# Each matmul of a convolution issued as two matmuls of 64 weight columns

## Chip, cores and metric

The kernel runs on one core of a Trainium2 chip. The metric is the device time in microseconds of one execution on that core; a time of a kernel is the median of its runs.

## The reference

The input `x` has 8 images of 8 channels and 1024 x 1024 pixels in float32. Two layers follow each other. In each, the layer's input is normalized in 4 groups of 2 channels over a whole image, goes through a 3x3 convolution with 8 input and 8 output channels and a padding of one, gets a bias, and is added to the layer's input.

```python
def _gn(v, G=4, eps=1e-5):
    B_, C_, H_, W_ = v.shape
    g = v.reshape(B_, G, C_ // G, H_, W_)
    m = jnp.mean(g, axis=(2, 3, 4), keepdims=True)
    s = jnp.var(g, axis=(2, 3, 4), keepdims=True)
    return ((g - m) / jnp.sqrt(s + eps)).reshape(v.shape)
...
x = x + _L0_conv_ref(_gn(x), L0_conv_weight, L0_conv_bias)
x = x + _L1_conv_ref(_gn(x), L1_conv_weight, L1_conv_bias)
```

## The kernel before

**Tiles.** A tile is 16 image rows of all 8 channels, laid on the 128 partitions as (row, channel), with the 1024 pixels of a row in the free dimension. It gives 14 output rows, so an image has 74 tiles, and the two layers of eight images have 1184. The last tile of an image (`edge == "bottom"`) has few rows, and its three products are stacked into one with 96 partitions.

**The convolution as matmuls.** The weights are spread into banded 128 x 128 matrices, one for each of the three horizontal taps `kw`. The vertical taps and the channels lie in the band. For precision weights and data are split into two float16 parts, `w_high`, `w_low` and `high`, `low`, and three products are summed: `w_high` x `high`, `w_low` x `high`, `w_high` x `low`. In `convolve` (line 497 on) a tile thus takes 3 products x 3 taps x 2 halves of a row = 18 matmuls at line 514, each with 128 weight columns and 512 moving columns, and each with a weight load of its own. They sum into `conv`, one PSUM bank for each half of a row, two sets of banks for alternate tiles. The last one of a tile raises `conv_done`.

**Around them.** SP loads tiles into `x_in` (layer 0 from `x`, layer 1 from the internal `y`, or from `y_cache`, which keeps the last 22 tiles of layer 0 in the core) and 16-row pieces of a coming image into `chunks` (lines 334 and 402). ACT normalizes a tile to `x_hat` (line 463), adds the bias to the residual `resid` (line 443) and rounds to `high` (line 469). DVE computes `low` = `x_hat` - `high` (line 308; POOL does it in the first phase), evacuates `conv` with scale and residual into `y_out` or `y_cache` (line 661), and takes the moments of `y` (line 686) and of `chunks` (lines 580 and 581). POOL issues the stores (lines 739 and 747). Groups of tiny float32 matmuls into `stat` (lines 479 to 494) share the statistics between partitions; there are four groups for each image.

**Order of the work.** Every engine walks the same list of tiles, which is written out by hand. `walk_first` does layer 0 of the first image. `walk_middle` alternates tiles of layer 1 of one image with tiles of layer 0 of the next; it stands in a hardware loop over images (`eng.Fori(1, B - 1)`, line 196, six rounds) and once more behind it. `walk_last` does layer 1 of the last image. Inside, four tiles form the body of shorter hardware loops (line 155). Counted in the program's text, the first walk has 30 tile bodies, the body of the loop over images 40, its copy behind the loop 36 and the last walk 18. A tile waits on PE for `high`, for the evacuation of the tile two before it (`y_ready`), and ahead of the third product for `low`.

Of the kernel before, what the change touches and what calls it, by code (L numbers as in the profile page):

```python
# [35 lines left out]
P = 128  # L36
# [4 lines left out]
TAPS = 3  # L41
BANK = 512
# [16 lines left out]
def conv_preact_program(nc, x, weight0, weight1, bias0, bias1, avg_x, avg_y, avg_y_last,  # L59
# [134 lines left out]
    def walk(eng, do):  # L194
        walk_first(eng, do)
        with eng.Fori(1, B - 1) as b:
            walk_middle(eng, do, b, True)
        walk_middle(eng, do, B - 1, False)
        walk_last(eng, do)

    def number(k):
        return 4 * k.q + k.slot

    def after(k, back):

        if isinstance(k.q, int) and 4 * k.q + k.slot - back < 0:
            return None
        return 4 * k.q + (k.slot - back + 1)

    def y_image(k, stage):  # L210

        if k.layer == 1:
            return k.image + 1
        return k.image - (stage > 0)
# [9 lines left out]
    with ExitStack() as ctx:  # L224
# [42 lines left out]
        conv = ctx.enter_context(nc.psum_tensor("conv", [P, 2, HALVES, BANK], F32))  # L267
# [205 lines left out]
        @block.tensor  # L473
        def _(pe):
            def sum_mean(l, image):

                pe.wait_ge(chain[l], image * (KX, KY)[l] + 1 + l)
                if l == 0:
                    pe.matmul(stat[0][:, 0:1], avg_x_sb[:, :], mv[0][:, 0:1], start=True,
                              stop=True).then_inc(mean_summed[0], 1)  # L480
                else:
                    pe.matmul(stat[1][:, 0:1], avg_y_sb[:, :], mv[1][:, 0:1], start=True, stop=False)
                    pe.matmul(stat[1][:, 0:1], avg_y_last_sb[:, :], mv_last[:, 0:1], start=False,
                              stop=True).then_inc(mean_summed[1], 1)

            def sum_var(l, image):

                pe.wait_ge(chain[l], image * (KX, KY)[l] + 3 + 3 * l)
                if l == 0:
                    pe.matmul(stat[0][:, 2:4], avg_x_sb[:, :], mv[0][:, :], start=True,  # L490
                              stop=True).then_inc(var_summed[0], 1)
                else:
                    pe.matmul(stat[1][:, 2:4], avg_y_sb[:, :], mv[1][:, :], start=True, stop=False)
                    pe.matmul(stat[1][:, 2:4], avg_y_last_sb[:, :], mv_last[:, :], start=False,
                              stop=True).then_inc(var_summed[1], 1)

            def convolve(k):
                l, ps = k.layer, k.slot % 2
                pe.wait_ge(high_ready, number(k) + 1)

                if (done := after(k, 2)) is not None:
                    pe.wait_ge(y_ready, done)
                if k.edge == "bottom":

                    products = ((w_last, high, STACK * LAST_K),)
                    pe.wait_ge(low_ready, number(k) + 1)
                else:
                    products = ((w_high, high, P), (w_low, high, P), (w_high, low, P))
                for part, (w, v, kk) in enumerate(products):
                    if part == 2:  # L510
                        pe.wait_ge(low_ready, number(k) + 1)
                    for kw in range(TAPS):
                        for half in range(HALVES):
                            last = pe.matmul(  # L514
                                conv[:, ps, half, :], w[0:kk, l, kw, :],
                                v[0:kk, k.slot, half * BANK + kw:half * BANK + kw + BANK],
                                start=(part == 0 and kw == 0),
                                stop=(part == len(products) - 1 and kw == TAPS - 1))
                last.then_inc(conv_done, 1)
                if k.x_stage == 1:  # L520
                    sum_mean(0, k.image + 1 if l == 0 else k.image + 2)
                if k.x_stage == 2:
                    sum_var(0, k.image + 1 if l == 0 else k.image + 2)
                for stage in k.y_stage:
                    if stage == 1:
                        sum_mean(1, y_image(k, stage))
                    if stage == 2:
                        sum_var(1, y_image(k, stage))

            pe.wait_ge(consts_loaded, 16 * (2 * ROWS_IN + 4))  # L530
            sum_mean(0, 0)
            sum_var(0, 0)
            pe.wait_ge(stack_ready, 1)
            walk(pe, convolve)

        @block.vector
# [264 lines left out]
```

## Time and profile before

| | before |
|---|---|
| median of 3 runs | 5256.83 us (5240.13 to 5261.06) |
| span of the profiled execution | 5264.5 us |
| PE, matmuls | 4727.6 us (90%), 21216 |
| PE, weight loads | 2051.1 us (39%), 21216 |
| DVE | 4204.9 us (80%) |
| ACT | 3780.4 us (72%) |
| POOL | 814.5 us (15%) |
| mean traffic with HBM | 239 GB/s |

The profiled execution's own time is not given apart from its span; the span is 7.7 us above the median of the runs and 3.4 us above the longest of them. Busy time is the time in which an engine has at least one instruction in work. Matmuls overlap one another, so the mean duration of one times their number is more than PE's busy time. Weight loads are listed as an engine of their own (PEld), since they overlap matmuls. Line numbers are those of the kernel before.

### The profile page before, as it was taken

The numbers are of one execution on the slowest core, as the hardware profiler recorded it, in microseconds if no ns is written. First come the engines' busy times: TensorE is split into PE (matmuls) and PEld (weight loads), VectorE is DVE, ScalarE is ACT, GpSimd is POOL, SyncE is SP. The second block draws the span as 40 slices with busy tenths as digits, with TensorE's granted clock in tenths as the row PEclk, the third lists the DMA queues.
The fourth block names the chain that finished last, engine by engine and source line by source line (L and its number), as shares of the span: only waits on it lengthen the run. The fifth ranks groups of instructions, "written<-read, shape, count | busy, mean of one in ns | idle before, by whom it ended". The sixth has DMA issues, their size and how long they took to land.

```text
span 5264.5 us, 79098 instructions
## 1 busy us (share of the span) xinstructions
PE 4727.6 (90%) x21216; PEld 2051.1 (39%) x21216; DVE 4204.9 (80%) x4828; ACT 3780.4 (72%) x3581; POOL 814.5 (15%) x1264
## 2 busy tenths in 40 slices
PE   0688998899988998999989899988998889999999
PEld 0233433334333443334433344333443334444444
DVE  5788887788878887778977788778887778777765
ACT  0567866777766777677767677676776678888786
POOL 0454111111111111111111111111111111111111
PEclk9999999999999999999999999999999999999999
DMA  9997788778887788877888778887788876687577
GB/s 231 277 326 195 240 264 270 236 207 243 272 272 235 206 246 273 271 227 208 251 271 270 231 204 254 269 265 229 212 255 276 256 229 188 215 253 217 152 222 218
DMA packets 369552, 1268.17 MB, mean 241 GB/s; under 512 B 59752, under 2 KB 60136, under 8 KB 369512
## 3 DMA queue, kind: packets, MB, share of 16 engines
q1 hardware_dynamic: 221944, 802.27, 53.7%
q0 software_dynamic: 144128, 465.17, 25.7%
q10 hardware_dynamic: 3440, 0.27, 0.1%
q8 instruction: 18, 0.29, 0.0%
q14 instruction: 22, 0.18, 0.0%
HBM read 796.39 MB, written 459.54 MB: 239 GB/s over the span
## 4 chain that ended last, share of the span: by engine, by line
PE 36%; DMA 28%; DVE 12%; issue 11%; ACT 7%; SPq 5%; DVEq 1%; ACTq 0%; POOL 0%; POOLq 0%
PE conv L514 36%; DMA x_in<-x 16%; DMA x_in<-y 8%; ACT high L469 4%; DVE y_moments L686 4%; DMA y_cache<-x 3%; SPq L334 2%; DVE x_moments L581 2%; DVE x_moments L580 2%; DVE y_out L661 1%; ACT x_hat L463 1%; ACT resid L443 1%; SPq L402 1%; DVE low L308 1%; SPq L345 1%
## 5 line engine op out<-in xcount | busy, mean ns | idle before, releaser
L514 PE MATMUL conv<-high,w_high 128*128 128x512 f16 x7008 | 1749.1, 385 | 346.9 <-ACT high L469 316.4
L463 ACT ACTIVATE x_hat<-x_in,affine 128x1024 f32<-128x1024 f32 x1008 | 1249.4, 1239 | 1061.1 <-DMA x_in<-y 737.6
L308 DVE TENSOR_TENSOR low<-x_hat,high 128x1024 f16<-128x1024 f32 x1095 | 1340.2, 1224 | 588.0 <-ACT high L469 585.8
L514 PE MATMUL conv<-high,w_low 128*128 128x512 f16 x7008 | 1747.0, 385 | 0.0
L514 PE MATMUL conv<-low,w_high 128*128 128x512 f16 x7008 | 1711.6, 379 | 0.0
L661 DVE SCALAR_TENSOR_TENSOR y_out<-conv,w_unscale,resid 128x1024 f32<-128x1024 f32 x1008 | 1285.9, 1276 | 320.2 <-PE conv L514 318.7
L469 ACT CAST high<-x_hat 128x1024 f16<-128x1024 f32 x1184 | 1221.9, 1032 | 0.5
L443 ACT ACTIVATE resid<-x_in,bias 128x1024 f32<-128x1024 f32 x1008 | 1142.1, 1133 | 78.2 <-DMA x_in<-x 62.0
L514 PEld LDWEIGHTS conv<-high,w_high 128*128 128x128 f16 x7008 | 657.9, 98 | 1276.5 <-issue 396.2
L514 PEld LDWEIGHTS conv<-high,w_low 128*128 128x128 f16 x7008 | 691.4, 99 | 874.9 <-issue 62.1
L514 PEld LDWEIGHTS conv<-low,w_high 128*128 128x128 f16 x7008 | 681.2, 97 | 847.8 <-issue 12.7
L747 POOL DMA_DIRECT2D out<-y_out x592 | 351.2, 593 | 2575.3 <-DVE y_out L661 2550.0
L686 DVE BATCH_NORM_STATS2 y_moments<-y_out 128x512 f32 (+1 forms) x832 | 532.5, 682 | 9.1 <-DVE y_out L661 8.8
L747 POOL DMA_DIRECT2D y<-y_out x416 | 221.9, 533 | 1060.0 <-DVE y_out L661 1042.9
L463 ACT ACTIVATE x_hat<-y_cache,affine 128x1024 f32 (+1 forms) x176 | 218.2, 1240 | 173.1 <-DMA y_cache<-y_cache 96.6
L580 DVE BATCH_NORM_STATS2 x_moments<-chunks 128x512 f32 (+1 forms) x448 | 303.0, 676 | 0.0
L581 DVE BATCH_NORM_STATS2 x_moments<-chunks 128x512 f32 (+1 forms) x448 | 302.8, 676 | 0.0
L661 DVE SCALAR_TENSOR_TENSOR y_cache<-conv,w_unscale,resid 128x1024 f32 (+1 forms) x176 | 225.2, 1280 | 48.3 <-PE conv L514 47.3
L443 ACT ACTIVATE resid<-y_cache,bias 128x1024 f32 (+1 forms) x176 | 199.5, 1134 | 39.5 <-DMA y_cache<-y_cache 33.4
L686 DVE BATCH_NORM_STATS2 y_moments<-y_cache (+1 forms) x336 | 215.1, 682 | 2.0 <-DVE y_cache L661 1.4
L308 POOL TENSOR_TENSOR low<-x_hat,high 128x1024 f16<-128x1024 f32 x73 | 151.0, 2068 | 213.6 <-ACT high L469 213.5
L739 POOL DMA_DIRECT2D y_cache<-y_cache x168 | 86.0, 512 | 488.5 <-DVE y_cache L661 482.0
(59 smaller groups left out, 319.0 us busy)
## 6 DMA issues: line engine op xcount, KB each, us to landing
x_in<-x SPq DMA_DIRECT2D x576, 512.0 KB
out<-y_out POOLq DMA_DIRECT2D x584, 448.0 KB, 6.3
chunks<-x SPq DMA_DIRECT2D x448, 512.0 KB, 5.2
x_in<-y SPq DMA_DIRECT2D x408, 512.0 KB
y<-y_out POOLq DMA_DIRECT2D x416, 448.0 KB, 5.6
y_cache<-x SPq DMA_DIRECT2D x64, 512.0 KB, 16.2
y_cache<-y_cache SPq DMA_DIRECT2D x184, 32.0 KB
y_cache<-y_cache POOLq DMA_DIRECT2D x168, 32.0 KB, 4.3
```

Source lines behind the costliest of these rows:

```text
L308: eng.tensor_tensor(low[:, slot, 1:W + 1], x_hat[:, slot % 2, :], high[:, slot, 1:W + 1], ALU.subtract).then_inc(low_ready, 1)
L334: sp.dma_start(buffer, src).then_inc(signal, 16)
L443: nc.scalar.activation(resid[:, k.slot, :], src, ACT.Identity, scale=1.0, bias=bias[:, l:l + 1])
L463: nc.scalar.activation(x_hat[:, k.slot % 2, :], src, ACT.Identity, scale=affine[l][:, a:a + 1], bias=affine[l][:, a + 1:a + 2]).then_inc(x ...
L469: act.copy(high[:, k.slot, 1:W + 1], x_hat[:, k.slot % 2, :]).then_inc(high_ready, 1)
L514: last = pe.matmul(conv[:, ps, half, :], w[0:kk, l, kw, :], v[0:kk, k.slot, half * BANK + kw:half * BANK + kw + BANK], start=(part == 0 an ...
L580: nc.vector.bn_stats(x_moments[:, bass.ds(c.index * 12, 6)], buffer[:, 0:BANK])
L581: nc.vector.bn_stats(x_moments[:, bass.ds(c.index * 12 + 6, 6)], buffer[:, BANK:2 * BANK]).then_inc(chunk_done, 1)
L661: nc.vector.scalar_tensor_tensor(dst, conv[:, k.slot % 2, :, :].rearrange("p h n -> p (h n)"), w_unscale[:, l:l + 1], resid[:, k.slot, :], ...
L686: last = nc.vector.bn_stats(y_moments[:, bass.ds((k.tile * HALVES + half) * 6, 6)], src)
L739: pool.dma_start(dst, in_cache(tile, C, 2 * C)).then_inc(stored[k.slot], 16)
L747: pool.dma_start(dst, y_out[C:C + n * C, k.slot, :]).then_inc(stored[k.slot], 16)
```

## The change

Every matmul at line 514 is issued twice, once with the weight columns 0 to 63 into the partitions 0 to 63 of `conv`, and once with the columns 64 to 127 into the partitions 64 to 127, both on the same 512 moving columns of the same 128 partitions (96 in the bottom tiles). The matmul's line becomes 515.

```diff
                     for kw in range(TAPS):
                         for half in range(HALVES):
-                            last = pe.matmul(
-                                conv[:, ps, half, :], w[0:kk, l, kw, :],
-                                v[0:kk, k.slot, half * BANK + kw:half * BANK + kw + BANK],
-                                start=(part == 0 and kw == 0),
-                                stop=(part == len(products) - 1 and kw == TAPS - 1))
+                            for cols in (slice(0, P // 2), slice(P // 2, P)):
+                                last = pe.matmul(
+                                    conv[cols, ps, half, :], w[0:kk, l, kw, cols],
+                                    v[0:kk, k.slot, half * BANK + kw:half * BANK + kw + BANK],
+                                    start=(part == 0 and kw == 0),
+                                    stop=(part == len(products) - 1 and kw == TAPS - 1))
                 last.then_inc(conv_done, 1)
```

On PE, one of the bodies of line 155 inside the loop over images reads as follows before the change; the last two tiles and the branch back are shown. A row stands for a matmul and its load, with the partitions and columns that it writes and their number.

```order
L499 ISA
L502 REGISTER_ALU
L514 MATMUL conv<-high,w_high 128x512 x6
L514 MATMUL conv<-high,w_low 128x512 x6
L514 MATMUL conv<-low,w_high 128x512 x6
L499 REGISTER_ALU
L514 MATMUL conv<-high,w_high 128x512 x6
L514 MATMUL conv<-high,w_low 128x512 x6
L514 MATMUL conv<-low,w_high 128x512 x6
L155 REGISTER_ALU
L155 COMPARE_AND_BRANCH
```

The same place on PE with the change:

```order
L499 ISA
L502 REGISTER_ALU
L515 MATMUL conv<-high,w_high 64x512 x12
L515 MATMUL conv<-high,w_low 64x512 x12
L515 MATMUL conv<-low,w_high 64x512 x12
L499 REGISTER_ALU
L515 MATMUL conv<-high,w_high 64x512 x12
L515 MATMUL conv<-high,w_low 64x512 x12
L515 MATMUL conv<-low,w_high 64x512 x12
L155 REGISTER_ALU
L155 COMPARE_AND_BRANCH
```

Nothing changes its place. Each group of six matmuls has become one of twelve on 64 partitions, in which the two halves alternate, and the waits and branches between the groups are as they were. The other engines' instructions are the same.

## Rows read from the trace of the kernel before

**Rows 1.** The page: span, busy time, slices of PE and of its clock.

```profile
span 5264.5 us, 79098 instructions
...
PE 4727.6 (90%) x21216; PEld 2051.1 (39%) x21216; DVE 4204.9 (80%) x4828; ACT 3780.4 (72%) x3581; POOL 814.5 (15%) x1264
...
PE   0688998899988998999989899988998889999999
...
PEclk9999999999999999999999999999999999999999
```

**Rows 2.** The page, groups of line 514: busy us, mean ns | idle before.

```profile
L514 PE MATMUL conv<-high,w_high 128*128 128x512 f16 x7008 | 1749.1, 385 | 346.9 <-ACT high L469 316.4
...
L514 PE MATMUL conv<-low,w_high 128*128 128x512 f16 x7008 | 1711.6, 379 | 0.0
...
L514 PEld LDWEIGHTS conv<-high,w_high 128*128 128x128 f16 x7008 | 657.9, 98 | 1276.5 <-issue 396.2
```

**Rows 3.** Busy time by stretches in which PE is nearly always busy.

```profile
core 0: us, PE busy (x) PEld busy (x) DVE busy (x) ACT busy (x) POOL busy (x), PEclk, DMA share, GB/s
...
4400.00:4900.00 500.00, 498.96 (x2301) 222.90 (x2300) 388.30 (x388) 416.08 (x389) 71.87 (x128) 1.00 0.72 221
...
sum 1580.00, PE 1565.24 PEld 694.93 DVE 1280.36 ACT 1275.11 POOL 224.50; mean PE 195.66 PEld 86.87 DVE 160.05 ACT 159.39 POOL 28.06
```

**Rows 4.** The chain of waits, 4400 to 4900 us.

```profile
by line: PE conv L514 99.5%; DVE y_out L661 0.2%; DVE y_moments L686 0.1%; issue 0.1%
...
4402.29 497.72 PE conv L514 x2294
```

**Rows 5.** The chain of waits, 1300 to 1800 us.

```profile
by line: DMA x_in<-x 28.8%; PE conv L514 16.5%; issue 14.3%; DMA x_in<-y 7.5%; ACT high L469 6.3%; DVE y_moments L686 4.9%; SPq L334 3.1%; DVE x_moments L581 2.9%; DVE x_moments L580 2.7%; SPq L402 2.1%; ACT x_hat L463 1.5%; SPq L345 1.3%; 
```

**Rows 6.** Busy time of the same stretch; columns as in rows 3.

```profile
1300.00:1800.00 500.00, 452.58 (x2011) 194.01 (x2010) 406.95 (x462) 359.20 (x341) 63.38 (x113) 0.98 0.82 251
```

**Rows 7.** The chain of waits in order of time, one round of four tiles.

```profile
3003.82 1.04 ACT high L469
...
3004.98 4.09 PE conv L514 x18
...
3009.75 0.68 DVE y_moments L686
...
3011.02 0.60 DVE x_moments L581
...
3014.06 8.47 DMA x_in<-x
...
3022.96 1.03 ACT high L469
```

**Rows 8.** Timeline of PE, then of its weight loads: start, us, instructions.

```profile
3004.98 1.47 PE L514 MATMUL conv<-high,w_high 128*128 128x512 f16 x6 [2.54 <-ACT high L469]
3006.30 1.46 PE L514 MATMUL conv<-high,w_low 128*128 128x512 f16 x6
...
3004.98 0.98 PEld L514 LDWEIGHTS conv<-high,w_high 128*128 128x128 f16 x6 [3.03 <-issue]
3006.08 1.18 PEld L514 LDWEIGHTS conv<-high,w_low 128*128 128x128 f16 x6
```

**Rows 9.** Line 514: ns min/median/max, first and last start us.

```profile
L514 PEld LDWEIGHTS conv<-high,w_high x7008: 95/97/291, 161.5 to 5250.7; 128*128 128x128 f16 x195
L514 PE MATMUL conv<-high,w_high x7008: 376/379/634, 161.5 to 5250.9; 128*128 128x512 f16 x195
L514 PEld LDWEIGHTS conv<-high,w_low x7008: 95/97/152, 163.6 to 5252.0; 128*128 128x128 f16 x195
```

**Rows 10.** The chain of waits at the end of the program.

```profile
5249.98 1.30 DVE y_out L661
```

**Rows 11.** The page: the instruction queues, and the issues of 32 KB.

```profile
q8 instruction: 18, 0.29, 0.0%
...
y_cache<-y_cache POOLq DMA_DIRECT2D x168, 32.0 KB, 4.3
```

## The prediction, before the change was run

> **What bounds the kernel now.** I read the page first. PE is the busiest engine, with 4727.6 us of the span of 5264.5 us, DVE has 4204.9 us and ACT 3780.4 us [rows 1]. Nearly all of PE's time is line 514: 21,120 fp16 matmuls of 128 weight columns on 512 moving columns, 7008 for each of the three products and 96 for the bottom tiles [rows 2]. The slices of PE are not alike: some are full, most are at eight or nine tenths, and the clock is at its full level nearly everywhere [rows 1]. So the question is where PE is the path.
>
> The table of stretches answers for the full slices. I picked eight with 1580 us together, in which PE is busy for 1565.2 us; in the longest one 2301 matmuls take 498.96 us, which is **216.8 ns per matmul** [rows 3]. The chain of waits over that stretch is PE for 99.5% [rows 4]. Here whatever a matmul gets longer is paid in full.
>
> In the rest, the chain of waits of a typical stretch is mostly transfers: PE's line is 16.5% of 500 us [rows 5], though PE is busy for 452.6 us of it [rows 6]. The chain in order of time shows the round: ACT writes `high`, PE does 18 matmuls in 4.09 us, DVE takes moments, the queue of SP then issues loads, a load takes 8.47 us, and the next `high` begins 19.14 us after the first [rows 7]. So of PE's time here 82.5 us of 452.6 us, or 18%, is on the path.
>
> Last the timing inside PE. Six matmuls from 3004.98 to the next group at 3006.30 are 220 ns apart, while one matmul reads as 379 ns, so a matmul's tail lies under the next one's stream. The first load of the next group starts at 3006.08, 0.22 us before its matmul, thus when the previous matmul starts [rows 8]. The load takes 97 ns [rows 9] and is hidden under 217 ns of streaming.
>
> **The change part by part.** It removes 21,120 matmuls and adds 42,240 with half the weight columns and the same 512 moving columns, each with a load of its own. Nothing moves on the other engines: `conv_done` still follows the last matmul of a tile, and DVE still evacuates the same 128 partitions.
>
> 1. *Streaming.* The trace of before has no matmul on half of the columns, so its price is bounded. The lower end is nothing: the second half streams in its own 64 columns of the array while the first half streams in the others. The upper end is one more full stream, 216.8 ns, if the two take turns. No row lies between; that the tail of one matmul and the stream of the next share the array [rows 8] says only that it doesn't work on one matmul at a time. I take the lower end for the streaming itself, because the halves share no output partition and no column of the array. The rule: the Trainium skill, TensorEngine Tiling (Array Packing), section Tiling Modes, states that tiles operate independently, with loads and matmuls of different tiles in parallel, and has two tiles of 128x64. By that rule the streaming costs nothing. No row here shows it.
>
> 2. *A matmul's fixed part.* 512 columns at 2.4 GHz are 213.3 ns, and the spacing is 216.8 ns [rows 3], so 3.5 ns of each are not streaming. I charge this once more per pair. In the stretches where PE is the path there are 1565.2 / 0.2168 = 7220 matmuls: 7220 x 3.5 ns = 25 us. The other 13,900 are paid at 18%: 13,900 x 3.5 ns x 0.18 = 9 us. In general one nanosecond per pair costs 7.2 + 2.5 = 9.7 us. The bounds are 0 and 74 us (all on the path).
>
> 3. *Loads.* Two loads of 64 columns must fit under one spacing. One of 128 columns takes 97 ns [rows 9]; half the columns should take between half of that and all, so a pair needs 97 to 194 ns, less than 216.8. Cost nothing, as long as a load may run under the matmuls of both halves. If that cover goes, see the first rival. A gain from shorter loads is excluded: the first matmul after a wait starts together with its load already [rows 8], so there is no exposed load to shorten.
>
> 4. *Instruction fetch.* The page shows 18 packets and 0.29 MB in one instruction queue [rows 11]. The program text has 124 tile bodies for PE, with 36 loads and matmuls each: 4464 instructions, 65 bytes for each if this queue is PE's. The loop over images holds 40 bodies, 94 KB, and runs six times without more packets, so its text stays in the engine. After the change it is 187 KB. If that no longer stays, five returns to its head must fetch. The nearest row for a small transfer is 4.3 us from issue to landing, for 32 KB [rows 11]: 5 x 4.3 = 21 us at most, 0 at least; I take the middle, 11 us, as it is unknown whether the text still fits. The pages that follow come in order, and a page of 16 KB (0.29 MB / 18) lasts PE 12 us or more, so they are hidden. The Trainium skill, Runtime: NRT & Kernel Launch, section Instruction fetch mechanics, gives PE 128 KiB of instruction memory, refilled in blocks of 16 KiB; by it the loop fits before and doesn't after.
>
> 5. *Change between forms.* The 32 groups of statistics matmuls keep 128 columns. If the array has to empty at each of 64 changes, each costs at most 379 - 217 = 162 ns [rows 9]: 10 us. I take 0, since those groups mostly stand behind waits on DVE.
>
> Sum: 25 + 9 + 11 = 45 us, 5264.5 + 45 = 5309.5 us of span. The median of the runs is 5256.8, 7.7 below the profiled span, so I forecast **5302 us**, 0.9% slower. With all bounds at their upper end (74 + 21 + 10 = 105) it is 5362, so its own range is 5283 to 5362.
>
> **The rivals.**
>
> *Exposed loads.* The two halves stream together, but a load must wait until the matmul of its own half has ended. Then a pair takes 216.8 plus 48 to 97 ns, 265 to 314 ns. PE is then the path everywhere: 161.5 us until the first matmul [rows 9], 21,120 pairs, 14.5 us after the last evacuation starts [rows 10], and 0.5% of waits as in [rows 4], less 7.7: 5790 to 6830 us. Against it speaks that a load runs under the matmul before it today [rows 8]; for it, that this was only seen for the whole array. The Trainium skill, TensorE: Matmul & The Clock Gate, section The mechanism, says that a load overlaps matmuls in flight only when the row group differs; both halves here have the same rows. By that rule this rival comes true, while the rows of today's kernel, same row group and overlapped, disagree with it in its plain form.
>
> *The halves take turns.* Each matmul streams its 512 columns alone: 2 x 216.8 ns per pair, 21,120 x 0.4336 = 9158 us, with the same ends about 9370 us. For it: the moving data come from the same 128 partitions, and nothing in the trace shows two streams entering the array at once. Against it: nothing but the separate columns, so it keeps a fair chance.
>
> *No cost at all* (the other side). The second matmul is issued within the stream of the first and the pair still takes 216.8 ns; the loop's text costs nothing or its fetch falls into waits. Time 5257, from 5240 (the lowest run) to 5283. It decides as long as the pair stays below 216.8 + 26/9.7 = 219.5 ns with no fetch. For it: the 3.5 ns may be a pause that each half keeps by itself while the other half streams. Against it: both halves come through one queue, in which matmuls start in order [rows 8].
>
> *The text is fetched badly.* Each of 58 further pages (five rounds of 187 KB in 16 KB) stalls PE for 4.3 us: 250 us more, 5550 us. PE needs 12 us for a page, so I give it little.
>
> *The change does nothing*: the pair is fused again when built. The order of instructions shows both in place, so again little; it would give 5257.
>
> **How the numbers follow.** About 0.5%, 26 us, can be told from no change. Forecast 0.33; no cost 0.30, of which 0.03 more than 0.5% faster by chance; exposed loads 0.15; taking turns 0.18; bad fetch 0.02; nothing changed 0.02. Faster 0.03; same 0.27 + 0.02 = 0.29; slower 0.33 + 0.15 + 0.18 + 0.02 = 0.68. The range leaves out taking turns (0.18) and little else: 5240 to 6850 us.
>
> **What the changed profile would show.** Steps 1 to 3: in 4400 to 4900 us some 4560 matmuls of 64 columns, in starts that come in pairs about 220 ns apart, loads at 50 to 97 ns, and the chain of the other stretches still mostly transfers. Step 4: about 36 packets in the instruction queue if the text stays, some 94 if it doesn't. Exposed loads would show as a spacing of 265 to 314 ns per pair, PE busy in every slice, and each load starting only after a matmul of its own half has ended. Taking turns: every matmul 217 ns after the one before it, PE at ten tenths from the first tile on, and ACT and DVE waiting for PE. The forecast is wrong if a pair's spacing lies outside 217 to 224 ns, or if another engine's instructions get longer.

## The result, and the profile after

| | before | with the change |
|---|---|---|
| median | 5256.83 us (5240.13 to 5261.06, 3 runs) | 5288.18 us (5271.23 to 5291.28, 3 runs) |
| span of the profiled execution | 5264.5 us | 5269.5 us |

The ratio is 1.0057, with a 95% interval of 1.0033 to 1.0081. It was measured again in more rounds (first experiment below): 1.0066, 1.0041 to 1.0092. So the change costs about 0.6%, some 30 us; 42,240 matmuls take practically the time of 21,120. The two profiled executions differ by only 5 us in span. A single span varies by more than the loss, so the traces are used for where time goes inside them, and the medians of one comparison for how much.

The page of the changed kernel, rows that answer to [rows 1, 2, 11]:

```profile
span 5269.5 us, 121338 instructions
...
PE 4742.1 (90%) x42336; PEld 2587.5 (49%) x42336; DVE 4203.8 (80%) x4828; ACT 3782.1 (72%) x3581; POOL 814.7 (15%) x1264
...
q8 instruction: 105, 1.72, 0.1%
...
L515 PE MATMUL conv<-high,w_high 128*64 128x512 f16 x14016 | 1766.5, 386 | 328.2 <-ACT high L469 301.2
...
L515 PEld LDWEIGHTS conv<-high,w_high 128*64 128x64 f16 x14016 | 830.9, 110 | 1087.5 <-issue 393.1
```

Twice as many matmuls, of the same 386 ns each, and PE's busy time grew by 14.5 us. PEld has twice the loads and some 26% more busy time. The row that stands out is the instruction queue (the transfers that bring program text to the engines): 105 packets of 16 KB where there were 18. The stretch of [rows 3] that is PE throughout, in the table of stretches (columns as there):

```profile
4400.00:4900.00 500.00, 498.72 (x4599) 321.39 (x4597) 388.07 (x388) 416.50 (x390) 71.81 (x128) 1.00 0.73 222
```

That is 498.72 / (4599 / 2) = 216.9 ns per pair, against 216.8 ns per single matmul before. The second half is free here. The durations at line 515, as in [rows 9]:

```profile
L515 PEld LDWEIGHTS conv<-high,w_high x14016: 106/109/178, 157.1 to 5255.7; 128*64 128x64 f16 x198
L515 PE MATMUL conv<-high,w_high x14016: 376/379/636, 157.1 to 5255.9; 128*64 128x512 f16 x198
```

A load of 64 columns takes 109 ns, longer than the 97 ns of a load of 128.

**Where the time went.** A longer text can be felt where the program jumps back to text that it has left, and that is the branch of the loop over images at line 196. The sequencer is the part of an engine that reads the program and hands instructions on. This is the branch on PE's sequencer (PEldq), before and then with the change; a row gives the durations in ns, min/median/max:

```profile
L196 PEldq COMPARE_BRANCH  x6: 76/207/211, 1170.7 to 4395.7; - x6
```

```profile
L196 PEldq COMPARE_BRANCH  x6: 83/5212/5954, 1146.7 to 4402.0; - x6
```

Five of the six branches jump back (the sixth leaves the loop, 83 ns). They last 5.0 to 6.0 us in place of 0.2 us. The branches of the short loops inside (line 155) stay at 0.2 us. During the third branch, from 2442.86 us on for 5.48 us, two pages of text are fetched; no packet of this queue shows around the same branch before (2455 to 2470 us). The DMA view of 2442.9 to 2448.3 us:

```profile
q8 instruction: 2, 0.03, 4.3%
```

The timeline of PE around this branch shows what comes of it; it is the same place as 2460.3 us before. First before:

```profile
2462.76 1.46 PE L514 MATMUL conv<-low,w_high 128*128 128x512 f16 x6
2464.55 1.46 PE L514 MATMUL conv<-high,w_last 96*128 96x512 f16 x6 [0.32 <-DVE high L305]
2466.96 1.47 PE L514 MATMUL conv<-high,w_high 128*128 128x512 f16 x6 [0.95 <-DVE y_out L661]
```

With the change:

```profile
2443.82 1.47 PE L515 MATMUL conv<-low,w_high 128*64 128x512 f16 x12
2448.74 2.77 PE L515 MATMUL conv<-high,w_last 96*64 96x512 f16 x12 [3.45 <-DVE y_out L662]
2451.27 2.37 PE L515 MATMUL conv<-high,w_high 128*64 128x512 f16 x10
2453.84 0.64 PE L515 MATMUL conv<-high,w_high 128*64 128x512 f16 x2 [0.20 <-issue]
```

PE works off what was queued until 2445.29, then stands still for 3.45 us, and goes on 0.4 us after the branch ends (2442.86 + 5.48 = 2448.34). The trace puts the wait down to DVE's `y_out`, but that is not what ended it: a branch isn't among the releasers that the profile knows. This tile needs the evacuation of the tile two before it, and DVE's last part of `high`. The timeline of DVE has both done by 2445.31 us:

```profile
2441.52 1.28 DVE L662 SCALAR_TENSOR_TENSOR y_out<-conv,w_unscale,resid 128x1024 f32<-128x1024 f32 x1 [0.27 <-PE conv L515]
2444.09 1.22 DVE L305 TENSOR_TENSOR high<-x_hat,high 32x1024 f16<-32x1024 f32 x1 [1.29 <-ACT high L469]
```

The `y_out` that ends at 2447.82 is that of the tile just ahead. So without the branch PE would have gone on about as before, where the wait was 0.32 us. The chain of waits makes the same mistake, and shows only the last 0.91 us, between DVE's end and PE's start, as "issue" (time in which the engine waited for nothing that the profile shows):

```profile
2445.38 1.25 DVE y_moments L687 x2
2446.63 1.20 DVE y_out L662
2447.82 0.91 issue
2448.74 4.91 PE conv L515 x22
```

And a second cost comes behind the first. The first group of twelve after the stop takes 2.77 us and the next ten matmuls 2.37 us, where a group took 1.46. The table of stretches gives the granted clock (third number from the end):

```profile
2449.00:2453.00 4.00, 4.00 (x21) 1.90 (x19) 2.50 (x4) 4.00 (x5) 0.00 (x0) 0.50 0.97 286
...
2460.00:2464.00 4.00, 4.00 (x40) 2.53 (x38) 3.25 (x4) 3.04 (x4) 0.60 (x1) 1.00 0.39 121
```

After 3.45 us without a matmul the clock is granted at 0.50, the level of 1.2 GHz, and 21 matmuls start in 4 us; at full level it is 37 (two for each 216.9 ns). Before, at the same place, the waits of 0.32 and 0.95 us leave it at the full level (first of the two rows below). And the clock doesn't fall every time: the second row is the first return with the change, behind a stop of 2.99 us, with 34 matmuls at 1.00.

```profile
2466.00:2470.00 4.00, 3.05 (x15) 1.38 (x15) 4.00 (x5) 4.00 (x5) 0.52 (x1) 1.00 0.54 146
```

```profile
1152.00:1156.00 4.00, 3.82 (x34) 2.38 (x36) 4.00 (x5) 4.00 (x5) 0.61 (x2) 1.00 0.85 216
```

The five returns side by side. The last two columns go from the start of the last group ahead of the stop to the start of the seventh group behind the bottom tile's (2443.82 to 2460.89 us for the third, 2462.76 to 2474.78 us before), and so hold everything that a return costs PE there:

| return | stop with the change | clock behind it | this way, before | this way, with the change |
|---|---|---|---|---|
| 1 | 2.99 us | 1.00 | 12.21 us | 13.81 us |
| 2 | 3.05 us | 1.00 | 12.38 us | 14.03 us |
| 3 | 3.45 us | 0.52 for 6.1 us | 12.02 us | 17.07 us |
| 4 | 3.31 us | 0.50 for 9.5 us | 12.15 us | 19.08 us |
| 5 | 3.92 us | 0.51 for 5.7 us | 12.05 us | 17.42 us |

A return at full clock costs some 1.6 us, one with the clock down 5.1 to 6.9 us. Together it is 20.6 us, two thirds of the loss; the rest is within what the medians can tell. In the last four PE stands once more on "issue", some 3 to 6 us after it went on, for 0.20 us and in the fourth for 1.00 us. That this is the next page is likely, but was not followed.

### The profile page after: what moved, and what is told of

Read it like the earlier page. It is cut to its first block, busy times and chain, and to the rows that moved or that the text cites. A ratio compares the mean times of both kernels' runs of the same rounds, so it can differ in the third digit from the quotient of the medians.

```text
span 5269.5 us, 121338 instructions
## 1 busy us (share of the span) xinstructions
PE 4742.1 (90%) x42336; PEld 2587.5 (49%) x42336; DVE 4203.8 (80%) x4828; ACT 3782.1 (72%) x3581; POOL 814.7 (15%) x1264
## 4 chain that ended last, share of the span: by engine, by line
PE 36%; DMA 27%; DVE 12%; issue 12%; ACT 7%; SPq 5%; DVEq 1%; ACTq 0%; POOL 0%; POOLq 0%
PE conv L515 36%; DMA x_in<-x 14%; DMA x_in<-y 9%; ACT high L469 4%; DVE y_moments L687 4%; DMA y_cache<-x 2%; DVE x_moments L582 2%; SPq L334 2%; DVE x_moments L581 2%; DVE y_out L662 1%; ACT resid L443 1%; ACT x_hat L463 1%; DVE low L308 1%; SPq L402 1%; SPq L345 1%
## 5 line engine op out<-in xcount | busy, mean ns | idle before, releaser
L515 PE MATMUL conv<-high,w_high 128*64 128x512 f16 x14016 | 1766.5, 386 | 328.2 <-ACT high L469 301.2
L515 PE MATMUL conv<-high,w_low 128*64 128x512 f16 x14016 | 1765.9, 386 | 0.0
L515 PE MATMUL conv<-low,w_high 128*64 128x512 f16 x14016 | 1728.1, 379 | 0.0
L515 PEld LDWEIGHTS conv<-high,w_high 128*64 128x64 f16 x14016 | 830.9, 110 | 1087.5 <-issue 393.1
L515 PEld LDWEIGHTS conv<-high,w_low 128*64 128x64 f16 x14016 | 871.0, 111 | 694.7 <-issue 51.3
L515 PEld LDWEIGHTS conv<-low,w_high 128*64 128x64 f16 x14016 | 859.1, 110 | 674.2 <-issue 14.4
```

The source lines that it names most:

```text
L515: last = pe.matmul(conv[cols, ps, half, :], w[0:kk, l, kw, cols], v[0:kk, k.slot, half * BANK + kw:half * BANK + kw + BANK], start=(part = ...
```

## Experiments

Three sets of four kernels, each compared with the kernel before on the same chip. The chips of the three sets differ a little (the kernel before takes 5249, 5244 and 5279 us), so ratios are compared and not times. The branch's durations and the packets are those of one profiled execution each.

**The change again**, in more rounds.

> The changed kernel again, in more rounds against the kernel before. Theory 'fetch': pairs of halves overlap fully and what is lost is a stop of PE's instruction stream when the text of the loop over images no longer stays, so some 0.2 to 0.6% slower (5270 to 5290 us), 105 packets in the instruction queue. Theory 'pair': each pair costs some nanoseconds, the same total, but the spacing of pairs in a full stretch is above 217.5 ns. Theory 'nothing': the first comparison was chance, ratio 0.998 to 1.002.

Ratio 1.0066 (1.0041 to 1.0092), again 105 packets. "Nothing" is out. The spacing of pairs speaks for the fetch, but what the loss is made of had to be shown by taking it apart.

**One half only.**

```diff
-                            for cols in (slice(0, P // 2), slice(P // 2, P)):
+                            for cols in (slice(0, P // 2),):
```

> Leaves out every matmul on the weight columns 64 to 127; the upper half of the output is not computed (its accumulators are cleared once at the start, and it is evacuated as before). 21,120 matmuls of 64 columns, the same number of instructions as before. Fetch: as before, ratio 0.998 to 1.002, 18 packets, since the second half was free and only the longer text cost. Pair: faster than the changed kernel by its whole loss, too. If two halves had shared anything (half a turn each), spacing would fall clearly below 216.8 ns and the time by percents; I expect 216.8 ns.

(DVE clears the upper partitions of `conv` once at the start, which the cut above leaves out.) Ratio 1.0000 (0.9985 to 1.0016), 18 packets, and 216.7 ns per matmul of 64 columns:

```profile
4400.00:4900.00 500.00, 500.00 (x2307) 251.77 (x2306) 386.44 (x385) 412.20 (x385) 71.85 (x128) 1.00 0.72 220
```

The loads, 110 ns on average here too, hide as before. One half alone takes as long as both where PE is the path.

**Halves outside, and inside, the loop over images.**

```diff
+                    columns = ((slice(0, P // 2), slice(P // 2, P)) if isinstance(k.image, int)
+                               else (slice(0, P),))
...
+                            for cols in columns:
```

(for the other kernel: `if not isinstance(k.image, int)`; the image is a plain number only in the text outside the loop).

> Halves only in the tiles outside the loop over images (first walk, the copy of the middle walk, last walk: half of the runtime's full stretches, and 840 of the last 900 us). The loop keeps its old text of 94 KB and returns without fetching. Fetch: as before, ratio 0.998 to 1.002, about 28 packets. Pair: about half of the changed kernel's loss, +0.25 to +0.35%.

> Halves only in the tiles inside the loop over images, whose text is then 187 KB, everything else as before. Fetch: all of the changed kernel's loss, ratio 1.003 to 1.006, about 95 packets, and the branch back to the loop's head takes about 5 us on PE's sequencer in place of 0.2. Pair: about half of the loss.

Outside only: 1.0010 (0.9994 to 1.0027), 29 packets. Inside only: 1.0057 (1.0036 to 1.0078), 93 packets. The branch of line 196, outside only and then inside only:

```profile
L196 PEldq COMPARE_BRANCH  x6: 76/208/211, 1152.8 to 4369.3; - x6
```

```profile
L196 PEldq COMPARE_BRANCH  x6: 79/5789/6533, 1152.1 to 4398.8; - x6
```

Nearly all of the last 850 us is PE's path, and has halves in the first of them; it costs nothing that can be measured. The loss sits where the slow branch is.

**Cut along the moving data.** Same number of instructions, but two matmuls that can't run side by side:

```diff
-                            for cols in (slice(0, P // 2), slice(P // 2, P)):
+                            for at in (0, BANK // 2):
```

> Each matmul is cut along the moving data in place of the weights: two matmuls of 128 weight columns on 256 moving columns. The same number of instructions and the same text as the changed kernel, but the two can't run side by side. What a matmul costs beyond its columns is then paid twice: with 216.8 - 213.3 = 3.5 ns, one pair takes about 220.3 ns and the time is that of the changed kernel plus 34 us, some 1.2% above before. If only the text mattered, it would be the changed kernel's 1.0066.

Ratio 1.0109 (1.0091 to 1.0127).

```profile
4400.00:4900.00 500.00, 498.90 (x4498) 438.07 (x4496) 381.21 (x382) 402.79 (x378) 70.71 (x126) 1.00 0.71 217
```

A pair takes 498.90 / 2249 = 221.8 ns, 4.9 ns more than a pair of halves. So a matmul has a part that doesn't shrink with its columns, and the second column half doesn't add one. It is a little more than the 3.5 ns expected; whether a load of 97 ns for every 111 ns adds to it wasn't taken apart. The 4.9 ns cost 1.0109 - 1.0066, 0.43% or 23 us (by the two intervals, give or take some 15): 4.6 us per nanosecond (1.5 to 8), about half of the 9.7 that the prediction reckoned. The last 850 us alone should give 4.9 / 216.8 x 850 = 19 us of it, so that little is left for the full stretches inside the loop over images. A likely reason is that they lie between stretches that wait for transfers, which take up the difference; no run shows that apart.

**Order A A B B.**

```diff
-                        for half in range(HALVES):
-                            for cols in (slice(0, P // 2), slice(P // 2, P)):
+                        for cols in (slice(0, P // 2), slice(P // 2, P)):
+                            for half in range(HALVES):
```

> The same matmuls as the changed kernel in the order A A B B (both row halves of the image with the first 64 weight columns, then both with the second 64). Theory 'in order, one stream per column half': a matmul starts when its own half is free and the one before it has started, so A1 | A2 with B1 | B2 with next A1: again two slots for four matmuls, time as the changed kernel (ratio 1.004 to 1.009). Rival 'only neighbours pair up' (the two must read the same moving data at the same time): nothing of the A A and B B overlaps, 9370 us.

Ratio 1.0056 (1.0041 to 1.0071), as the change. The halves need not alternate in the program. Which two run together isn't seen from this; the kernel with six of a half ahead, below, shows it.

**How much text fits.** Halves inside the loop, in one of four tiles (`and k.slot == 0`) and in two of four (`and k.slot % 2 == 0`).

> Halves only in one of four tiles inside the loop over images: the text of the loop is 40 x 45 instructions, 117 KB. Fetch with a store of 128 KB on PE: it still fits, so as before (ratio 0.998 to 1.002), fewer than 25 packets, and the branch back takes 0.2 us. If the loss came in proportion to what is split, +0.15%.

> Halves in two of four tiles inside the loop: 40 x 54 instructions, 140 KB. Fetch: it no longer fits, so the branch back takes about 5 us, some 60 packets, and most of the changed kernel's loss is there (ratio 1.003 to 1.006), though half as many matmuls are split. In proportion it would be +0.3%.

One of four: 1.0032 (1.0019 to 1.0045), 64 packets. Two of four: 1.0038 (1.0023 to 1.0052), 76 packets. The first missed what was expected: 117 KB of text don't stay either (sizes as the prediction counts them, 65 bytes for each load and matmul). The second came as expected, but a loss in proportion to what is split would give nearly the same. The first one's branch and its timeline at the third return:

```profile
L196 PEldq COMPARE_BRANCH  x6: 83/5686/5847, 1154.7 to 4383.4; - x6
```

```profile
2447.72 1.46 PE L517 MATMUL conv<-low,w_high 128*128 128x512 f16 x6
2451.43 0.81 PE L517 MATMUL conv<-high,w_last 96*128 96x512 f16 x3 [2.25 <-ACT high L469]
```

The branch is as slow as with all tiles split, but PE stands for 2.25 us, not 3.45, and the loss is half. The tile just ahead of the branch is unsplit here. The branch started at 2445.2 us and PE had work until 2449.18, for 4.0 us; with the change it was 2442.86 to 2445.29, 2.4 us. Both are about the same number of queued matmuls, 17 and 20, worth less time when a tile has twice as many. The clock fell behind one of the five returns here. So the loss is not in proportion to what is split (one of four would give 1.0016): it is the branch's 5 to 6 us less what is queued ahead of it, and the clock behind.

**PE's loop over images written out.**

```diff
+        if eng is nc.tensor:
+            for b in range(1, B - 1):
+                walk_middle(eng, do, b, True)
+        else:
+            with eng.Fori(1, B - 1) as b:
+                walk_middle(eng, do, b, True)
```

> The changed kernel, with the loop over images written out on PE alone (its other loops stay loops). PE's text becomes about 1.3 MB but never jumps back over more than one short body. Fetch: the stops at the five returns go (no branch of over 1 us on PE's sequencer) and with them the loss, ratio 0.998 to 1.002, still about 105 packets, as pages that come in order are fetched ahead. If the number of pages fetched were what costs, the ratio would stay at 1.006.

Ratio 1.0010 (0.9994 to 1.0025), 91 packets. Every matmul is split, almost as much text is fetched, and the loss is gone with the jumps back. The stops of 3 us and more are gone as well: at the same five places PE now stands for 1.2 us at most. This settles the cause: not the matmuls and not the fetching of pages in order at this pace, but the fetch behind a jump. What the kernel before does with its loop written out wasn't run; there the five branches last 0.2 us each, so that about 1 us is all that it could gain by them.

**All six of a half before the other six.**

```diff
+                    for cols in (slice(0, P // 2), slice(P // 2, P)):
                         for kw in range(TAPS):
                             for half in range(HALVES):
```

> The same matmuls, but in each product all six with the first 64 weight columns come before the six with the second 64. Theory 'in order, one stream per column half': B1 starts with A6, and the next A1 with B6, so a product takes 10 slots of 216.8 ns in place of 6: 361 ns per pair, 21,120 pairs, PE the path throughout, 7800 to 7900 us. If the queue could take the second half's matmuls out of order: as the changed kernel, 5280. If the halves overlapped only when neighbours: 11 slots, 8550 us.

Ratio 1.0078 (1.0051 to 1.0105). All expectations but the unlikely one were wrong: in the time the order costs nothing that stands out from the change. In the stretches where PE is the path a pair takes a little more than the change's 216.9 ns:

```profile
4400.00:4900.00 500.00, 498.11 (x4560) 318.47 (x4558) 393.91 (x419) 411.51 (x387) 71.40 (x127) 1.00 0.73 220
```

That is 498.11 / 2280 = 218.5 ns. In the timeline of PE a product's group of twelve should be of one kind; instead:

```profile
4600.92 0.38 PE L515 MATMUL conv<-high,w_high 128*64 128x512 f16 x1
4600.96 0.38 PE L515 MATMUL conv<-low,w_high 128*64 128x512 f16 x1
4601.14 0.38 PE L515 MATMUL conv<-high,w_high 128*64 128x512 f16 x1
4601.17 0.38 PE L515 MATMUL conv<-low,w_high 128*64 128x512 f16 x1
4601.35 1.07 PE L515 MATMUL conv<-high,w_high 128*64 128x512 f16 x8
```

The first two matmuls of the next product (its first half) start just ahead of the last two of this product (its second half), though they stand behind them in the program. Then eight start in pairs, which must be four of each half, though the program has the whole first half ahead of the second. Matmuls of different column halves thus start out of program order, about two slots apart, and the two that run together may stream different data (`high` and `low`).

**Quarters.**

```diff
-                            for cols in (slice(0, P // 2), slice(P // 2, P)):
+                            for cols in [slice(c, c + 32) for c in range(0, P, 32)]:
```

> Each matmul issued as four of 32 weight columns. A start after a load takes about 31 ns in the changed kernel's trace (the second of a pair), so four need 93 to 124 ns, less than 216.8, and the four again stream side by side: 216.8 ns per four. What is left is the text: 374 KB in the loop, the sequencer then runs only 1 us ahead of the array, so each return stops PE for about 4.5 to 5 us: ratio 1.007 to 1.010. If four streams can't run at once but two can, about 9370 us.

Ratio 1.0064 (1.0041 to 1.0086), 188 packets.

```profile
5000.00:5240.00 240.00, 238.91 (x4380) 131.78 (x4376) 150.00 (x136) 195.28 (x184) 34.03 (x61) 1.00 0.71 209
```

Four matmuls in 238.91 / 1095 = 218.2 ns: four streams run at once. The ratio lies just below the 1.007 to 1.010 expected. The stops at the returns did get longer, 4.10 to 5.06 us, and the clock fell behind all five, but the time doesn't tell this from the change's loss.

**Quarters on half of the moving columns**, eight matmuls for one.

> Each matmul issued as four of 32 weight columns on each of the two halves of its moving columns, eight in all. Four streams of 256 columns last 110 ns, four starts at 31 ns last 124 ns, so the issue becomes the limit: 248 ns per original matmul, 14% more than 216.8. PE's full stretches get longer by that and the others get nearly full: 5450 to 5600 us. If the starts cost nothing as long as they overlap, 220 ns and about 5320 us.

Ratio 1.0673 (1.0641 to 1.0705), median 5637 us, a little above the expected band, on the chip where the kernel before takes 5279 us. The kernel is so much longer that 4400 to 4900 us is not the place it is in the others: its loop over images ends at 4699.7 us. Two stretches tell more. The first lies inside a short loop behind that end; the second goes across the end, where the text is new or comes again in order:

```profile
4743.00:4863.00 120.00, 120.00 (x4327) 120.00 (x4322) 90.42 (x91) 96.57 (x91) 16.36 (x29) 1.00 0.60 184
4660.00:4740.00 80.00, 66.24 (x2148) 60.35 (x2152) 52.40 (x67) 51.58 (x50) 8.46 (x15) 0.96 0.53 147
```

```profile
q8 instruction: 366, 6.00, 0.5%
...
L516 PE MATMUL conv<-high,w_low 128*32 128x256 f16 x56064 | 1884.2, 278 | 112.6 <-issue 111.1
```

In the short loop, whose text is there already and for which the queue has no packet in these 120 us, eight matmuls take 120 / 540.9 = 221.9 ns. So the starts don't cost the expected 248 ns, and PE takes two matmuls of 32 columns every 55 ns. In the other stretch 17 packets come in 80 us, eight matmuls take 80 / 268.5 = 298 ns, and PE is idle for 14 us, all on "issue". Here pages that come in order are no longer hidden: by an estimate from 65 bytes for each instruction, a page of 16 KB holds some 16 of the original matmuls, 3.5 us of work at 221.9 ns, and one arrives every 80 / 17 = 4.7 us. That the pages and not the starts make the loss of 6.7% is read from these two stretches; no kernel was run that takes them apart.

## Why the prediction was right, and where its steps were not

The median of 5288 us lies 14 us under the forecast of 5302 and inside its range. What happened is a mixture: the pairs behave as in the rival *No cost at all*, and the text is fetched as in the forecast. By the prediction's own sign, a spacing outside 217 to 224 ns, the measured 216.9 ns speaks, narrowly, against its second step. Of its steps:

1. *Streaming* at nothing: right. 216.9 ns per pair against the 216.8 of [rows 3], one half alone the same time, four quarters nearly too.
2. *Fixed part*, 34 us: wrong, it is 0 to within 0.1 ns of a pair. Both halves keep their pause at the same time; that was the price in the "no cost" rival. And where such a cost exists (the cut along the moving data), a nanosecond per pair is worth about 4.6 us rather than 9.7. That PE is busy in nearly the whole of a stretch doesn't seem to make its time the program's, when a stretch that waits for transfers follows.
3. *Loads* hidden: right, though not for the size given: 109 ns each, 218 ns for the two, more than a spacing. They fit because loads of different halves overlap each other as well: PEld is busy for 321.39 us with 2298 pairs, 140 ns per pair.
4. *Instruction fetch*, 11 us with an upper bound of 21: the mechanism was right, 105 packets where 94 were forecast, and it is the whole loss that was found (inside the loop only 1.0057, loop written out 1.0010): about 30 us by the medians, 20.6 us at the five returns in the trace. The term was too small by a factor of two to three, for two reasons. The branch takes 5.2 us, 0.9 us more than the 32 KB transfer taken as the bound [rows 11], though 2.4 us of it are hidden by what is queued. And the stop can drop the clock behind it, which the sum didn't have: with it three of the five returns cost 5.1 to 6.9 us, the other two 1.6 us. The Trainium skill, Runtime: NRT & Kernel Launch, section Instruction fetch mechanics, tells of the jump that leaves the held pages and must wait for a fetch; the traces agree. It gives these pages as a window of two, which they don't bear out: the loop of 94 KB jumps back in 0.2 us. Its 128 KiB for PE is neither confirmed nor refuted: a loop of 94 KB stays and one of 117 KB doesn't, but the latter fills more than seven pages and can touch nine, which is more than 128 KiB.
5. *Change between forms* at nothing: right as far as can be told. The kernel with the loop written out has all of these changes, at 1.0010 (0.9994 to 1.0025).

So the sum was near by luck in part: one term was 34 us too large, another some 10 to 20 us too small. The cause that was forecast is there, at two to three times its price; a cost that was forecast at 34 us is not.

*Exposed loads* and *taking turns* are refuted by the spacing. The first had the rule of the Trainium skill, TensorE: Matmul & The Clock Gate, section The mechanism, that a load overlaps matmuls only where the row group differs. In this form it doesn't hold here: all these matmuls use the same row group, and their loads are hidden (216.9 ns per pair with two loads of 109 ns). The same section also lets a load into a background weight buffer go ahead; that would fit, but no run here shows such a buffer.

No kernel tried here is faster than the one before.

## What to carry to other kernels

Matmuls on separate column halves or quarters of the array run side by side with moving data of their own, so splitting the weight columns neither costs nor saves streaming time; cutting the moving columns costs a few nanoseconds for each further matmul (4.9 ns here). What such a split does cost is program text: look in the page at the packets of the instruction queue and at the branches of the outer loops on the engine's sequencer, and write out the loop whose text no longer stays, or keep it short. PE may also lose its clock when it stops for some microseconds (three of five times here), and a wait that the trace puts down to another engine can be the sequencer's.

## What was not expected of the hardware

- Loads of 64 weight columns take 109 ns, of 128 columns 97 ns, of 32 columns 97 ns.
- Matmuls of different column halves start out of program order (six of one half ahead of six of the other, ratio to before 1.0078, where strict order was estimated at about 1.5).
- Stops of 3.31, 3.45 and 3.92 us were followed by 5.7 to 9.5 us at half the granted clock, stops of 2.99 and 3.05 us in the same trace were not. A return thus costs one of two amounts, 1.6 us or 5.1 to 6.9 us.
- Text that comes in order is hidden at one page for each 14 us or so of matmuls (an estimate, 64 pairs at 216.9 ns; loop written out, 1.0010), and no longer at one page for each 3.5 us of them (17 packets in 80 us, PE idle for 14 us).
- The text of a loop stays up to somewhere between 94 and 117 KB on PE, counted by its loads and matmuls (0.2 us for the branch back, against 5.4 to 5.8 us).
